# A two-layer decoder on eight cores: biases of the first attention on VectorE, key and value work moved into the first norm, small loads from GpSimd

## The chip, the cores and the metric

The kernel runs on the 8 cores of one Trainium2 chip, one sequence (100 positions, width 256) on each core. The cores don't exchange anything. The metric is the device time of the slowest core in microseconds; the median of several executions is compared.

## The reference, cut to what matters

```python
# x: (8, 100, 256), ctx: (8, 361, 256)
x = LN(x + attn0(x))
x = LN(x + xattn(x, ctx))
x = LN(x + moe(x))        # 8 experts of 352, top 2, and a shared expert of 704 (done as 2 more units)
x = LN(x + attn1(x)); x = LN(x + gelu(x @ ctx.T) @ ctx); x = LN(x + channel_mix(x))

def attn0(x):
    h = (x - mean) / sqrt(var + eps) * norm_w + norm_b
    q, k, v = split(h @ qkv_w.T + qkv_b)                # each (100, 256)
    w = softmax(q.T @ (k * float32(1 / sqrt(100))), -1) # over channels: (256, 256)
    return (w @ v.T).T @ proj_w.T + proj_b + x
def xattn(x, c):  # 16 heads of 16; a query sees the key of its own position and the 64 before it
    q, k, v = rope(x @ q_w.T + q_b) / 4, rope(c @ k_w.T + k_b), c @ v_w.T + v_b
    return softmax(masked(q @ k.T)) @ v @ o_w.T + o_b
```

All data are 32-bit floats. The expert weights are split into a high and a low part, and each expert product is done as three.

## The kernel before, in words

Every engine has its own queue, written out by hand in program order, and waits on semaphores that others raise. The first stages have no loop over rows: 100 rows fit on the 128 partitions, and the 256 channels are two chunks of 128 (`KC` = 2). A product of 32-bit floats is recorded as two matmul instructions, a transpose as one.

The order on TensorE is: nine warm-up matmuls of 512 columns (`keep_warm`, L400), the transposes of the normalized input (L374), the bias rows of q and k (`row_added`, L380: a matrix whose first row is one, times a matrix whose first row is the bias), the input doubled (`twice`, L412: the residual of the norm and of the attention in one product, into the bank `Y1`), the products of k and q with their weights, the bias row of the projection, the scores in two halves, the values, the first half of the second attention's keys (`keys1(0)`), the transposes of the exponentials, `keys1(1)`, the product with the values, the projection. Then comes the first norm. In its shadow TensorE does the second attention's values (with a bias row) and the bias of its queries; after it the transposes of the norm's output, the queries, the scores in four groups of four heads (`scores1`), transposes, values and the output projection, whose residual (L377) and bias row are two products into `Y2`. Then come the router and ten expert units `u` with gate, up and down products.

VectorE and ScalarE do the rest: the norm's statistics (L916, L921), ln and exp for the deviation (L732, L734), copies out of the banks, maxima and exponentials, k scaled (L954), q copied (L756), v with its bias (L762), the keys with their bias (L766), swapped for the rotation (L965). ScalarE sums the output weights' columns (L796), and GpSimd subtracts the mean from them (L712). Then ScalarE's queue holds the high parts of the expert weights of units 0 and 1 (`split_hi`, L739), and behind them the exponentials of the second attention (L805, L814). The other high parts are spread over the later stages by a table (`ACT_HI`); the low parts are on GpSimd (L719) and VectorE (L1011).

GpSimd fills constants, turns the keys of the second attention (L693 to L699, four instructions for each half; L699 makes a block matrix), splits the router's weights, subtracts the means, and then does its list of low parts.

Sync issues all loads of the first stages but two, in the order in which they are written: input, half of the q/k weights, the bias rows (after VectorE has cleared their tiles), v weights, context, key weights, projection, rotation table, query bias, query weights, value weights, output weights, identity, mask, router weights, and then twelve expert parts (`u_raw`, L307: 704 KB for gate and up, 384 KB for down). ScalarE issues the constants and the other half of the q/k weights.

## Time and profile before

| | us |
|---|---|
| median of 3 runs (lowest, highest) | 100.85 (100.46, 103.15) |
| the profiled execution, its own time | 101.2 |
| span of its slowest core (core 5), first to last instruction | 99.2 |
| spans of cores 0 to 7 | 97.1, 98.8, 99.1, 96.2, 96.7, 99.2, 97.1, 97.3 |
| busy on core 5: TensorE, VectorE, ScalarE, GpSimd | 88.2, 58.0, 61.3, 44.7 |

The profile is of one execution. Its time is 2.0 us longer than the span of the slowest core. Times in the rows below count from the first instruction of the core that they belong to.

### The profile page before, as it was taken

The page shows a single profiled execution, that of the slowest core. Times are in us where ns is not written, and L with a number is a line of the kernel's source. Part 1 is how long each engine was busy: PE and PEld are TensorE (multiplying, and loading weights), DVE is VectorE, ACT ScalarE, POOL GpSimd, SP SyncE. Part 2 cuts the span into 40 slices and gives each one's busy share as a digit, 9 for nine tenths or more (in the row PEclk, how much of TensorE's full clock was granted, in tenths as well). Part 3 has the DMA queues.
Part 4 walks back from the last instruction along what each step waited for, and adds up shares of the span by engine and source line. Part 5 has one row for each costly group of instructions (what it writes and reads, how often), then busy time and mean ns, then how long its engine had stood idle before and what let it go on. Part 6 is the DMA issues. An engine that isn't in the chain of part 4 may idle for free.

```text
span 99.2 us, 1604 instructions; the slowest of 8 cores (96.2 to 99.2 us)
## 1 busy us (share of the span) xinstructions
PE 88.2 (89%) x570; PEld 71.2 (72%) x570; DVE 58.0 (59%) x127; ACT 61.3 (62%) x131; POOL 44.7 (45%) x45
## 2 busy tenths in 40 slices
PE   6979999999999799999989999998899989995900
PEld 2256697795796499999969999996686764762600
DVE  5420144437762568939999989992326544636370
ACT  3310178498899699879859786547415422679640
POOL 3100008999999999999878993000000000000000
PEclk9999999999999999999999999999999999999999
DMA  2999899999999998899871899200000000000001
GB/s 43 158 279 269 254 280 279 329 313 349 322 277 329 300 274 244 254 307 294 339 258 5 250 256 357 76 7 0 0 0 7 0 0 0 0 0 0 0 0 41
DMA packets 7166, 16.74 MB, mean 169 GB/s; under 512 B 1248, under 2 KB 3061, under 8 KB 7160
## 3 DMA queue, kind: packets, MB, share of 16 engines
q1 hardware_dynamic: 6872, 16.32, 53.4%
q10 hardware_dynamic: 288, 0.34, 2.0%
q8 instruction: 4, 0.07, 0.3%
q14 instruction: 2, 0.02, 0.0%
HBM read 16.55 MB, written 0.10 MB: 168 GB/s over the span
## 4 chain that ended last, share of the span: by engine, by line
PE 73%; DVE 8%; ACT 7%; DMA 4%; issue 3%; SPq 1%; DVEq 0%
PE banks L364 48%; DMA row_qk<-in_bias_qk 4%; PE banks L380 3%; PE banks L553 3%; PE banks L477 3%; DVE stats L916 2%; ACT u_hi L739 2%; PE banks L636 2%; PE banks L377 2%; PE banks L482 2%; ACT lnv L732 2%; PE banks L652 1%; PE banks L505 1%; PE banks L662 1%; ACT rstd L734 1%
## 5 line engine op out<-in xcount | busy, mean ns | idle before, releaser
L719 POOL TENSOR_TENSOR u_lo<-u_raw,u_hi 128x704 fp32r<-128x704 f32 (+1 forms) x19 | 34.9, 1865 | 1.6 <-ACT u_hi L739 1.4
L739 ACT ACTIVATE u_hi<-u_raw 128x768 fp32r<-128x768 f32 (+1 forms) x18 | 18.7, 1079 | 0.0
L1011 DVE TENSOR_TENSOR u_lo<-u_raw,u_hi 128x768 fp32r<-128x768 f32 (+1 forms) x9 | 16.8, 1892 | 0.0
L364 PE MATMUL banks<-u_hi,x2T_hi 128*100 128x352 f32 x40 | 13.1, 328 | 0.0
L364 PE MATMUL banks<-u_hi,x2T_lo 128*100 128x352 f32 x40 | 12.9, 324 | 0.0
L364 PE MATMUL banks<-u_lo,x2T_hi 128*100 128x352 f32 x40 | 12.9, 323 | 0.0
L400 PE MATMUL banks<-warm 128*128 128x512 bf16 x30 | 10.1, 457 | 0.9 <-POOL epsb L679 0.9
L364 PE MATMUL banks<-u_hi,hidT_hi 128*100 128x256 f32 x30 | 9.1, 302 | 0.0
L364 PE MATMUL banks<-u_hi,hidT_lo 128*100 128x256 f32 x30 | 8.4, 281 | 0.0
L364 PE MATMUL banks<-u_lo,hidT_hi 128*100 128x256 f32 x30 | 8.4, 279 | 0.0
L854 ACT ACTIVATE hidT_hi<-banks 128x300 fp32r<-128x300 f32 x10 | 4.2, 422 | 5.6 <-PE banks L553 5.6
L1066 DVE SCALAR_TENSOR_TENSOR hid<-banks,wtm,sg 100x352 f32<-100x352 f32 x10 | 5.8, 578 | 2.3 <-PE banks L364 1.8
L400 PEld LDWEIGHTS banks<-warm 128*128 128x128 bf16 x30 | 3.3, 116 | 4.7 <-issue 2.3
L364 PEld LDWEIGHTS banks<-u_lo,x2T_hi 128*100 128x100 f32 x40 | 6.6, 165 | 0.0
L364 PEld LDWEIGHTS banks<-u_hi,x2T_lo 128*100 128x100 f32 x40 | 6.6, 165 | 0.0
L364 PEld LDWEIGHTS banks<-u_hi,x2T_hi 128*100 128x100 f32 x40 | 6.6, 164 | 0.0
L848 ACT ACTIVATE sg<-banks,rstd 100x352 f32<-100x352 f32 x10 | 5.5, 550 | 1.0 <-PE banks L364 0.9
L732 ACT ACTIVATE lnv<-mv,epsb 100x1 f32<-100x1 f32 x7 | 2.1, 297 | 5.9 <-DVE mv L921 5.9
L693 POOL TENSOR_TENSOR k1t<-k1p,rope 128x100 f32<-128x100 f32 x2 | 0.8, 394 | 10.8 <-ACT k1p L766 10.8
L364 PEld LDWEIGHTS banks<-u_hi,hidT_hi 128*100 128x100 f32 x30 | 4.9, 164 | 0.1
L364 PEld LDWEIGHTS banks<-u_lo,hidT_hi 128*100 128x100 f32 x30 | 5.0, 165 | 0.0
L1071 DVE TENSOR_TENSOR hidT_lo<-banks,hidT_hi 128x300 fp32r<-128x300 f32 x10 | 4.6, 464 | 0.5 <-ACT hidT_hi L854 0.2
(212 smaller groups left out, 183.5 us busy)
## 6 DMA issues: line engine op xcount, KB each, us to landing
u_raw<-in_units SPq DMA_DIRECT2D x10, 704.0 KB, 9.4
u_raw<-in_units SPq DMA_DIRECT2D x10, 384.0 KB, 13.7
wq<-in_wq SPq DMA_DIRECT2D x1, 512.0 KB, 16.8
wo<-in_wo SPq DMA_DIRECT2D x1, 512.0 KB, 6.8
cT<-in_cT SPq DMA_DIRECT2D x1, 261.0 KB, 6.2
qkv_w<-in_qk_w ACTq DMA_DIRECT2D x1, 256.0 KB, 4.5
qkv_w<-in_qk_w SPq DMA_DIRECT2D x1, 256.0 KB, 5.2
qkv_w<-in_v_w SPq DMA_DIRECT2D x1, 256.0 KB, 5.3
```

Of the source, the lines that this page charges most:

```text
L364: done = mm(dst, a, b, start=start and n == 0, stop=stop and n == len(pairs) - 1)
L380: mm(dst, first_row[:], row, start=start, stop=False)
L400: mm(IDLE[stage][:], warm[:].broadcast_to([P, P]), warm[:].broadcast_to([P, 512]), start=True, stop=True)
L477: mm(bank, q1r[:, c], k1blk[:, u], start=False, stop=True).then_inc(s1_ps, 1)
L719: G.tensor_tensor(u_lo[slot][:, piece], u_raw[slot][:, piece], u_hi[slot][:, piece].bitcast(F32), ALU.subtract).then_inc(u_split[part, u % ...
L732: A(lnv[0:S, n:n + 1], mv[0:S, n, 1:2], ACT.Ln, bias=epsb[0:S], scale=float(shrunk_by ** 2)).then_inc(ln_lg, 1)
L739: A(u_hi[u % SLOTS][:, cols], u_raw[u % SLOTS][:, cols], ACT.Copy).then_inc(u_split[part, u % SLOTS], 1)
L848: A(sg[0:S, u % 2], GATE[u % 2][0:S, 0:I], ACT.Silu, scale=rstd[0:S, 2:3]).then_inc(silu_ready, 1)
L854: A(hidT[0][:, u % 2], group(HIDT[u % 2][:, 0:IC * S]), ACT.Copy).then_inc(hidT_hi, 1)
L1011: V.tensor_tensor(u_lo[slot][:, cols], u_raw[slot][:, cols], u_hi[slot][:, cols].bitcast(F32), ALU.subtract).then_inc(u_split[part, u % SL ...
L1066: V.scalar_tensor_tensor(out=hid[0:S, u % 2, 0:I], in0=UP[u % 2][0:S, 0:I], scalar=wtm[0:S, w:w + 1], in1=sg[0:S, u % 2], op0=ALU.mult, op ...
L1071: V.tensor_tensor(hidT[1][:, u % 2], group(HIDT[u % 2][:, 0:IC * S]), hidT[0][:, u % 2].bitcast(F32), ALU.subtract).then_inc(hidT_lo, 1)
```

## The change

- The biases of q and k are no longer matmuls. ScalarE issues a load of both into 100 partitions behind its half of the q/k weights; VectorE scales the half of k, and adds them as it takes k and q out of the banks.
- The queries are computed in two halves of 128 channels; each half of the scores waits for its own. There are ten warm-up matmuls.
- The bias of the projection is loaded into row 100 of the input's tile, and `twice` gets a row of ones: doubled input and bias are one product. In the same way the output bias goes into row 100 of `X[2]`, with `once`; ScalarE subtracts its mean and issues the copy of the row.
- The first half of the second attention's keys is split around the transposes of the exponentials; the second half comes after the projection, and ScalarE takes it out behind the norm's deviation.
- VectorE takes the first attention's values out, instead of ScalarE, and the second attention's values, with a bias loaded into 100 partitions; the two copies of the turned exponentials change engines.
- The norm's transposes are replaced by a product: the input without its mean (`less_mean`) times a diagonal of the deviations (`spread`).
- GpSimd issues six loads: the projection's bias, rotation table, query bias, value bias, mask (one quarter, which the matmul reads four times) and router weights. The 16-bit identity is made there.
- The output weights' means are subtracted on ScalarE, ahead of the expert splits.

The diff without the renamed semaphores and tiles:

```diff
@@ -308,23 +311,14 @@
             sp.dma_start(qkv_w[:, 1, 0:2 * D], I_["qk_w"][:, 1]).then_inc(ld_q, 16)
-            sp.wait_ge(cleared, 1)
-            load(row_qk[0:1], "bias_qk", ld_bqk)
-            sp.wait_ge(cleared, 2)
-            load(row_all[0:1], "bias_all", ld_b)
             load(qkv_w[:, :, 2 * D:3 * D], "v_w", ld_v)
...
             load(proj_w[:], "proj_w", ld_pw)
-            load(rope[:], "rope", ld_rope)
-            sp.wait_ge(cleared, 3)
-            load(rows[0:1], "rows", ld_rows)
+            sp.dma_start(row_o[0:1], I_["bias_all"][:, ALL_O:ALL_O + D]).then_inc(ld_bo, 16)
             sp.dma_start(xq_w[:, :, 0:D], I_["xq_w"][:, :, 0:D]).then_inc(ld_xq, 16)
...
             load(xo_w[:], "xo_w", ld_o)
-            load(identb[:], "identb", ld_mask)
-            load(maskb[0:S], "maskb", ld_mask)
-            load(gate_w[:], "gate_w", ld_mask)
             for part, u in FIRST_LOADS:
@@ -351,7 +345,8 @@
             sp.wait_ge(stored, 16)
-        LD_Q, LD_K, LD_MASK, LD_L1, LD_F, LD_R = [16 * n for n in (2, 2, 3, 4, 3, 3)]
+        READY_TWICE, READY_IDENTB, READY_ONCE, READY_GATE, READY_OM = 2, 4, 5, 7, 8
+        LD_Q, LD_K, LD_MASK, LD_L1, LD_F, LD_R = [16 * n for n in (2, 2, 2, 4, 3, 3)]
@@ -401,43 +396,38 @@
             pe.wait_ge(filled, SET_WARM)
-            keep_warm(0, 9)
+            keep_warm(0, 10)
             pe.wait_ge(ld_c, 16)
             to_channels(0, X[1])
-            pe.wait_ge(filled, SET_ONES)
-            pe.wait_ge(ld_bqk, 16)
-            for i in range(2):
-                row_added(QK0[i][0:S, 0:D], row_qk[:, i * D:(i + 1) * D], True)
-            pe.wait_ge(twice_ready, 1)
-            mm(Y1[0:S, 0:D], twice[0:S], X[0][0:S], start=True, stop=False)
+            pe.wait_ge(prepared, READY_TWICE)
+            pe.wait_ge(ld_bp, 16)
+            mm(Y1[0:S, 0:D], twice[0:S + 1], X[0][0:S + 1], start=True, stop=False)
             pe.wait_ge(ld_q, LD_Q)
...
             pe.wait_ge(xT_dve, 1)
-            for i in (1, 0):
-                product(QK0[i][0:S, 0:D], [(xT[:, k], qkv_w[:, k, i * D:(i + 1) * D]) for k in range(KC)],
-                        start=False).then_inc(qk0_ps, 1)
-            pe.wait_ge(ld_b, 16)
-            row_added(Y1[0:S, 0:D], row_all[:, ALL_PROJ:ALL_PROJ + D], False)
-            pe.wait_ge(q0_ready, 1)
-            pe.wait_ge(k0_ready, 1)
+            product(K0[0:S, 0:D], [(xT[:, k], qkv_w[:, k, D:2 * D]) for k in range(KC)]).then_inc(k0_ps, 1)
+            for c in range(KC):
+                product(Q0[c][0:S, 0:P], [(xT[:, k], qkv_w[:, k, chunk(c)]) for k in range(KC)]).then_inc(q0_ps, 1)
+            pe.wait_ge(k0_ready, 2)
             for q in range(KC):
+                pe.wait_ge(q0_ready, q + 1)
                 product(S0[q][:, 0:D], [(q0[0:S, chunk(q)], k0[0:S])]).then_inc(s0_ps, 1)
...
                 product(V0[:, m * S:(m + 1) * S], [(qkv_w[:, k, v], xT[:, k]) for k in range(KC)]).then_inc(v0_ps, 1)
-            pe.wait_ge(ld_k, LD_K)
-            keys1(0)
...
                 done.then_inc(e0T_ps, 1)
-            keys1(1)
+                if q == 0:
+                    pe.wait_ge(ld_k, LD_K)
+                done = mm(K1P[0][:, 0:S], xk_w[:, q, chunk(0)], cT[:, q, 0:S], start=(q == 0), stop=(q == KC - 1))
+            done.then_inc(k1_ps, 1)
             pe.wait_ge(v0_ready, KC)
             for q in range(KC):
-                pe.wait_ge(e0T_ready_act if q else e0T_ready_dve, 1)
+                pe.wait_ge(e0T_ready_dve if q else e0T_ready_act, 1)
                 product(A0T[q][:, 0:S], [(e0T[:, k, chunk(q)], v0T[:, k]) for k in range(KC)]).then_inc(a0T_ps, 1)
@@ -446,12 +436,16 @@
+            keys1(1)
             pe.wait_ge(ld_xv, 16)
-            row_added(V1P[0:S, 0:D], row_all[:, ALL_V:ALL_V + D], True)
-            product(V1P[0:S, 0:D], [(cT[:, k, 0:S], xv_w[:, k]) for k in range(KC)], start=False).then_inc(v1_ps, 1)
+            product(V1P[0:S, 0:D], [(cT[:, k, 0:S], xv_w[:, k]) for k in range(KC)]).then_inc(v1_ps, 1)
+            pe.wait_ge(filled, SET_ONES)
             pe.wait_ge(ld_rows, 16)
             query_rows(0)
-            to_channels(1, X[2])
+            pe.wait_ge(ln_less, 1)
+            pe.wait_ge(spread_ready, 1)
+            for k in range(KC):
+                product(XT[1][k][:, 0:S], [(less_mean[0:S, chunk(k)], spread[0:S])]).then_inc(xT_ps, 1)
             query_rows(1)
@@ -469,9 +463,10 @@
                     pe.wait_ge(v1_ready, 1)
+                    pe.wait_ge(prepared, READY_IDENTB)
                 elif u >= 2:
                     pe.wait_ge(k1_copied, u - 1)
-                mm(bank, identb[0:S, 0:S], maskb[0:S], start=True, stop=False)
+                mm(group(bank), identb[0:S, 0:S], maskb[0:S].unsqueeze(1).broadcast_to([S, QH, S]), start=True, stop=False)
                 pe.wait_ge(q1_ready, c + 1)
@@ -507,9 +502,10 @@
             transposes(E1T[0], 0, s1_exp, e1T_ps)
-            residual(Y2[0:S, 0:D], X[2][0:S])
-            pe.wait_ge(xo_centred, 1)
-            row_added(Y2[0:S, 0:D], row_all[:, ALL_O:ALL_O + D], False)
+            pe.wait_ge(prepared, READY_ONCE)
+            pe.wait_ge(ln_out, 2)
+            pe.wait_ge(ld_bo, 32)
+            mm(Y2[0:S, 0:D], once[0:S + 1], X[2][0:S + 1], start=True, stop=False)
             transposes(E1T[1], 1, s1_exp, e1T_ps)
@@ -532,7 +528,7 @@
             keep_warm(2, 1)
-            pe.wait_ge(gate_split, 2)
+            pe.wait_ge(prepared, READY_GATE)
             pe.wait_ge(x2_hi, KC)
@@ -675,15 +671,31 @@
             G = nc.gpsimd
+            def pool_load(dst, src, done):
+                G.dma_start(dst, src).then_inc(done, 16)
...
             G.memset(epsb[:], EPS).then_inc(filled, 1)
+            G.memset(twice[:], 1.0).then_inc(prepared, 1)
+            pool_load(X[0][S:S + 1], I_["bias_all"][:, ALL_PROJ:ALL_PROJ + D], ld_bp)
+            pool.wait_ge(ld_c, 16)
+            pool.wait_ge(prepared, 1)
+            G.tensor_scalar(twice[0:S], ident[0:S, 0:S], 2.0, None, ALU.mult).then_inc(prepared, 1)
+            pool_load(rope[:], I_["rope"], ld_rope)
+            pool.wait_ge(cleared, 1)
+            pool_load(rows[0:1], I_["rows"], ld_rows)
+            pool_load(bias_v[0:S], I_["bias_all"][:, ALL_V:ALL_V + D].broadcast_to([S, D]), ld_bv)
+            pool_load(maskb[0:S], I_["maskb"][:, 0:S], ld_mask)
+            pool_load(gate_w[:], I_["gate_w"], ld_mask)
             G.memset(first_row[:], 0.0).then_inc(filled, 1)
...
             G.memset(hid[0:S, :, I:IC * P], 0.0).then_inc(filled, 1)
-            pool.wait_ge(ld_c, 16)
-            G.tensor_scalar(twice[0:S], ident[0:S, 0:S], 2.0, None, ALU.mult).then_inc(twice_ready, 1)
+            G.memset(once[:], 1.0).then_inc(prepared, 1)
+            G.tensor_copy(identb[:], ident).then_inc(prepared, 1)
+            pool.wait_ge(prepared, 3)
+            G.tensor_copy(once[0:S], ident[0:S, 0:S]).then_inc(prepared, 1)
@@ -700,16 +712,11 @@
             pool.wait_ge(ld_mask, LD_MASK)
-            G.tensor_copy(gateT[0][:], gate_w[:]).then_inc(gate_split, 1)
-            pool.wait_ge(gate_split, 1)
-            G.tensor_tensor(gateT[1][:], gate_w[:], gateT[0][:].bitcast(F32), ALU.subtract).then_inc(gate_split, 1)
...
-            G.tensor_scalar(om[:], mu[:], -1.0, 1.0, ALU.mult, ALU.add).then_inc(om_ready, 1)
-            for c in range(KC + 1):
-                pool.wait_ge(xo_means, c + 1)
-                weights = xo_w[:, c - 1] if c else row_all[0:1, ALL_O:ALL_O + D]
-                mean = centre[:, c - 1:c] if c else centre[0:1, KC:]
-                G.tensor_scalar(weights, weights, mean, None, ALU.add).then_inc(xo_centred, 1)
+            G.tensor_copy(gateT[0][:], gate_w[:]).then_inc(prepared, 1)
+            pool.wait_ge(prepared, 6)
+            G.tensor_tensor(gateT[1][:], gate_w[:], gateT[0][:].bitcast(F32), ALU.subtract).then_inc(prepared, 1)
...
+            G.tensor_scalar(om[:], mu[:], -1.0, 1.0, ALU.mult, ALU.add).then_inc(prepared, 1)
             for part, u in POOL_LO:
@@ -746,29 +753,23 @@
             nc.scalar.dma_start(qkv_w[:, 0, 0:2 * D], I_["qk_w"][:, 0]).then_inc(ld_q, 16)
+            nc.scalar.dma_start(bias_qk[0:S], I_["bias_qk"].broadcast_to([S, 2 * D])).then_inc(ld_bqk, 16)
             nc.scalar.preload_act_table_set("natural_log_exp_and_others")
...
             A(xT[:, 0], XT[0][0][:, 0:S], ACT.Identity, bias=col(COL_B, 0), scale=col(COL_W, 0)).then_inc(xT_act, 1)
-            act.wait_ge(qk0_ps, 2)
-            A(q0[0:S], QK0[0][0:S, 0:D], ACT.Copy).then_inc(q0_ready, 1)
             for q in range(KC):
...
                 A(e0[:, q], S0[q][:, 0:D], ACT.Exp, bias=max0[:, q:q + 1], accum_out=sum0[:, q:q + 1]).then_inc(s0_exp, 1)
-            act.wait_ge(v0_ps, KC)
-            for m in range(KC):
-                A(v0T[:, m], V0[:, m * S:(m + 1) * S], ACT.Identity, bias=col(COL_V, m)).then_inc(v0_ready, 1)
...
+            act.wait_ge(e0T_ps, 1)
+            A(e0T[:, :, chunk(0)], E0T[0][:, 0:KC * P].rearrange("p (k q) -> p k q", k=KC), ACT.Copy).then_inc(e0T_ready_act, 1)
             keys1_copied(0)
-            act.wait_ge(e0T_ps, 2)
-            A(e0T[:, :, chunk(1)], E0T[1][:, 0:KC * P].rearrange("p (k q) -> p k q", k=KC), ACT.Copy).then_inc(e0T_ready_act, 1)
-            keys1_copied(1)
             act.wait_ge(a0T_ps, 1)
@@ -777,12 +778,14 @@
             scratch = e[:].rearrange("p g h s -> p (g h s)")
-            bias_o = row_all[0:1, ALL_O:ALL_O + D]
-            act.wait_ge(ld_b, 16)
-            A(unused_copy[0:1], bias_o, ACT.Copy, scale=-1.0 / D, accum_out=centre[0:1, KC:]).then_inc(xo_means, 1)
+            act.wait_ge(ld_bo, 16)
+            A(unused_copy[0:1], row_o[0:1], ACT.Copy, scale=-1.0 / D, accum_out=centre[0:1, KC:]).then_inc(xo_means, 1)
+            act.wait_ge(xo_means, 1)
+            A(row_o[0:1], row_o[0:1], ACT.Identity, bias=centre[0:1, KC:]).then_inc(xo_centred, 1)
             inverse_deviation(1)
-            act.wait_ge(v1_ps, 1)
-            A(v1a[0:S, :, 0:D0], V1P[0:S, 0:D].rearrange("p (h d) -> p h d", d=D0), ACT.Copy).then_inc(v1_ready, 1)
+            act.wait_ge(xo_centred, 1)
+            nc.scalar.dma_start(X[2][S:S + 1], row_o[0:1]).then_inc(ld_bo, 16)
+            keys1_copied(1)
@@ -795,7 +798,9 @@
                   accum_out=centre[:, c:c + 1]).then_inc(xo_means, 1)
-            act.wait_ge(xo_means, KC + 1)
+            for c in range(KC):
+                act.wait_ge(xo_means, c + 2)
+                A(xo_w[:, c], xo_w[:, c], ACT.Identity, bias=centre[:, c:c + 1]).then_inc(xo_centred, 1)
             split_hi("gu", 0)
@@ -941,8 +946,6 @@
-            V.memset(row_qk[:], 0.0).then_inc(cleared, 1)
-            V.memset(row_all[:], 0.0).then_inc(cleared, 1)
             V.memset(rows[:], 0.0).then_inc(cleared, 1)
@@ -950,13 +953,23 @@
             V.tensor_scalar(xT[:, 1], XT[0][1][:, 0:S], col(COL_W, 1), col(COL_B, 1), ALU.mult, ALU.add).then_inc(xT_dve, 1)
-            dve.wait_ge(qk0_ps, 1)
-            V.tensor_scalar_mul(k0[0:S], QK0[1][0:S, 0:D], SCALE0).then_inc(k0_ready, 1)
+            dve.wait_ge(ld_bqk, 16)
+            V.tensor_scalar_mul(bias_qk[0:S, D:2 * D], bias_qk[0:S, D:2 * D], SCALE0).then_inc(k0_ready, 1)
+            dve.wait_ge(k0_ready, 1)
+            dve.wait_ge(k0_ps, 1)
+            V.scalar_tensor_tensor(out=k0[0:S], in0=K0[0:S, 0:D], scalar=SCALE0, in1=bias_qk[0:S, D:2 * D],
+                                   op0=ALU.mult, op1=ALU.add).then_inc(k0_ready, 1)
+            for c in range(KC):
+                dve.wait_ge(q0_ps, c + 1)
+                V.tensor_tensor(q0[0:S, chunk(c)], Q0[c][0:S, 0:P], bias_qk[0:S, chunk(c)], ALU.add).then_inc(q0_ready, 1)
             for q in range(KC):
...
                 V.tensor_reduce(max0[:, q:q + 1], S0[q][:, 0:D], X_AXIS, ALU.max, negate=True).then_inc(s0_max, 1)
-            dve.wait_ge(e0T_ps, 1)
-            V.tensor_copy(e0T[:, :, chunk(0)], E0T[0][:, 0:KC * P].rearrange("p (k q) -> p k q", k=KC)).then_inc(e0T_ready_dve, 1)
+            dve.wait_ge(v0_ps, KC)
+            for m in range(KC):
+                V.tensor_scalar(v0T[:, m], V0[:, m * S:(m + 1) * S], col(COL_V, m), None, ALU.add).then_inc(v0_ready, 1)
+            dve.wait_ge(e0T_ps, 2)
+            V.tensor_copy(e0T[:, :, chunk(1)], E0T[1][:, 0:KC * P].rearrange("p (k q) -> p k q", k=KC)).then_inc(e0T_ready_dve, 1)
             dve.wait_ge(s0_exp, 2)
@@ -966,14 +979,22 @@
             keys1_swapped(0)
-            keys1_swapped(1)
             dve.wait_ge(s0_inv, 1)
...
             statistics(1)
-            normalized(1)
+            without_mean(1)
+            dve.wait_ge(ln_rs, 2)
+            V.tensor_scalar_mul(spread[0:S], ident[0:S, 0:S], rstd[0:S, 1:2]).then_inc(spread_ready, 1)
+            dve.wait_ge(ln_less, 1)
+            V.tensor_scalar_mul(X[2][0:S], less_mean[0:S], rstd[0:S, 1:2]).then_inc(ln_out, 1)
             chunk_copied(1, 1)
+            keys1_swapped(1)
+            dve.wait_ge(ld_bv, 16)
+            dve.wait_ge(v1_ps, 1)
+            V.tensor_tensor(v1a[0:S, :, 0:D0], V1P[0:S, 0:D].rearrange("p (h d) -> p h d", d=D0),
+                            bias_v[0:S].rearrange("p (h d) -> p h d", d=D0), ALU.add).then_inc(v1_ready, 1)
             dve.wait_ge(ld_rope, 16)
```

## Rows read from the trace of the kernel before

**Rows 1.** Spans of the cores: span, mean granted TensorE clock

```profile
core 3: 96.2 us, clock 0.985
...
core 5: 99.2 us, clock 0.999
```

**Rows 2.** The chain that ended last, core 5: start us, us, what

```profile
1.61 4.40 DMA row_qk<-in_bias_qk
...
6.14 2.00 PE banks L380 x4
...
8.99 2.43 PE banks L364 x8
...
11.90 2.45 PE banks L364 x16
...
14.78 1.50 PE banks L364 x12
...
17.48 0.44 DVE stats L916
...
33.94 4.60 PE banks L364 x30
...
68.47 0.02 issue
```

**Rows 3.** The same chain on core 3

```profile
6.81 1.73 PE banks L364 x8
...
31.17 4.60 PE banks L364 x30
...
65.58 0.02 issue
```

**Rows 4.** TensorE's timeline on core 5: start, us, instruction [idle before it <-releaser]

```profile
0.89 4.02 PE L400 MATMUL banks<-warm 128*128 128x512 bf16 x9 [0.89 <-POOL epsb L679]
...
5.31 0.57 PE L374 MATMUL banks<-consts,x 100*128 100x100 f32 x2 [0.40 <-DVE x L925]
...
6.14 2.00 PE L380 MATMUL banks<-row_qk,first_row 128*100 128x256 f32 x4 [0.26 <-DMA row_qk<-in_bias_qk]
```

**Rows 5.** TensorE's timeline on core 3

```profile
5.15 0.36 PE L374 MATMUL banks<-consts,x 100*128 100x100 f32 x2 [0.28 <-DVE x L925]
...
5.35 1.03 PE L380 MATMUL banks<-row_qk,first_row 128*100 128x256 f32 x4
```

**Rows 6.** VectorE on core 5, the key of the first attention

```profile
10.60 0.43 DVE L954 TENSOR_SCALAR k<-banks 100x256 f32<-100x256 f32 x1 [4.22 <-PE banks L364]
```

**Rows 7.** ScalarE's timeline on core 3 around the first expert weight splits

```profile
20.21 1.38 ACT L739 ACTIVATE u_hi<-u_raw 128x1408 fp32r<-128x1408 f32 x1 [0.98 <-DMA u_raw<-in_units]
...
21.50 1.03 ACT L805 ACTIVATE e<-banks,maxs 100x100 f32<-100x100 f32 x4
```

**Rows 8.** ScalarE's timeline on core 2, the same stretch

```profile
20.78 2.65 ACT L739 ACTIVATE u_hi<-u_raw 128x1408 fp32r<-128x1408 f32 x2
...
23.69 1.05 ACT L805 ACTIVATE e<-banks,maxs 100x100 f32<-100x100 f32 x4 [0.26 <-DVE maxs L987]
```

**Rows 9.** Core 1, the load of expert 1's gate and up weights alone, issued at 10.2

```profile
L307 SPq DMA_DIRECT2D u_raw<-in_units x1: 429/429/429, 10.2 to 10.2; - x1
...
DMA to landing us min/median/max: 11.4/11.4/11.4
```

**Rows 10.** Core 2, the load of the second half of the q/k weights alone

```profile
L310 SPq DMA_DIRECT2D qkv_w<-in_qk_w x1: 360/360/360, 1.2 to 1.2; - x1
...
DMA to landing us min/median/max: 6.1/6.1/6.1
```

**Rows 11.** Stretches of core 1: PE, PEld, DVE, ACT, POOL busy, PEclk, DMA share, GB/s

```profile
5.00:7.50 2.50, 1.71 (x6) 1.02 (x6) 0.38 (x1) 0.43 (x1) 0.00 (x0) 1.00 0.76 201
...
10.00:12.50 2.50, 2.46 (x12) 1.71 (x11) 0.57 (x2) 0.38 (x1) 0.00 (x0) 1.00 0.97 251
```

**Rows 12.** The page's groups: GpSimd's first key product

```profile
L693 POOL TENSOR_TENSOR k1t<-k1p,rope 128x100 f32<-128x100 f32 x2 | 0.8, 394 | 10.8 <-ACT k1p L766 10.8
```

29 lines of the change are left out of this document (16 added, 13 removed).

## The prediction

> **What bounds the kernel now.** I read the spans of the cores first: the slowest core sets the time, core 5 with 99.2 us, while core 3 needs 96.2 [rows 1]. Then the chain of work that ended last, on both. From the router to the last expert the two are alike: core 5 goes from 33.94 to 68.47, that is 34.5 us, core 3 from 31.17 to 65.58, 34.4 us [rows 2, 3]. So a core that comes to the experts early keeps what it has won, at least down to a start at 31.2, and the whole difference arises before. That stretch is the one to forecast.
>
> In it core 5 waits for the q/k bias until 6.0, then runs on TensorE almost without a gap: four bias matmuls for 2.00 us, the q/k products from 8.99 for 2.43, the scores from 11.90, and the first norm's statistics at 17.48 [rows 2]. The timeline shows why it is late: the warm-up matmuls stop at 4.91, TensorE idles 0.40 before the transposes and 0.26 before the bias matmuls, and those four need 2.00 us [rows 4]. On core 3 the idle gap is 0.28, and the same four take 1.03 [rows 5]: the ratio of 2.4 to 1.2 GHz, although the granted clock reads 1.00 in these stretches [rows 11]. The slow half of the cores thus does its bias and q/k matmuls at the lower level.
>
> The second thing to see is ScalarE on core 3. Its two first expert weight splits (L739) stand ahead of the attention exponentials (L805) in its queue. The second one waits 0.98 us for its DMA, starts at 20.21, and the exponentials start at 21.50 [rows 7]. On core 2 the same pair starts at 20.78 with no wait, and the exponentials are released by VectorE at 23.69 [rows 8]. So core 3, the fastest, already stands at the arrival of expert 1's weights. On core 1 that load is issued at 10.2 and takes 11.4, so it lands at 21.6 [rows 9].
>
> **The change part by part.** *Bias matmuls gone, biases on VectorE.* Four matmuls leave TensorE ahead of q/k (2.00 at the low level, 1.03 at the high one [rows 2, 5]), and the wait for a one-row load with them. TensorE then waits for the q/k weights instead, so far hidden: on core 2 the second half is issued at 1.2 and takes 6.1, so it lands at 7.3 [rows 10]. Another 200 KB (the bias for 100 rows) now travels behind the first half on ScalarE's queue; at the 201 GB/s of core 1 in that stretch [rows 11] this is 1.0 us if shared fully, nothing if it only fills gaps. K starts between 6.5 and 8.3, I take 7.3. Four matmuls of the key product at 0.22 (1.73 for eight [rows 3]) are 0.9, the first query half is four at 0.125 (1.50 for twelve [rows 2]), 0.5; VectorE's add of half a query is some 0.3 (0.43 for 256 columns [rows 6]), 0.15 for the hand-overs: scores start at 7.3 + 1.85 = 9.15 instead of 11.90, a gain of 2.7. The key's add (0.43) runs beside the query halves; the scaling of its bias (at most 0.43) is hidden if that bias lands by 7.5. If TensorE stays at the low level, the products cost 1.3 more and the gain is 1.4. I take the high level: a tenth warm-up matmul (0.43) fills the 0.40 gap, and the doubled-input matmul follows the transposes at once if its row, loaded from GpSimd, is there by 5.9.
>
> *Loads from GpSimd.* The trace before has none. Nearest rows: half a weight on the other queues in 6.1 at most [rows 10]; at the short end nothing, as GpSimd sits idle 10.8 us before its first key product [rows 12]. Six issues and the fill work have to fit in that gap; a bit under 1.8 us for each costs nothing. I take no cost. The 16-bit identity and a second ones matrix are made in the same gap; the mask matmul reads one quarter four times, at the old 400 columns.
>
> *Second keys moved into the norm, value copies to VectorE.* Between the first transposes and the value product TensorE no longer runs four key matmuls (4 x 0.125 = 0.5 [rows 2]). VectorE takes over two value copies of at most 0.43 each [rows 6], behind the two maxima, and its later copy of the turned weights ends 0.1 later than TensorE would be. Gain 0.4, bounds 0 and 0.5. GpSimd's second key block ends about 2 us later against the norm than now, some 0.8 before the third score matmul wants it.
>
> *Norm without X.* The mean is subtracted while ScalarE forms the deviation; a 100x100 scaling then replaces the 256-wide one, but two transposes become four matmuls, 0.25 more, and VectorE still writes X ahead of its half of the copy. Gain 0.1, bounds -0.3 and +0.3. ScalarE's extra DMA issue (some 0.4, as its others) holds its second key bias and its half of the copy, which are due just then; the row it sends has 6.7 us, from about 19.2 to 25.9 on core 5's clock, until TensorE wants it, more than the 6.1 of [rows 10].
>
> *Output weights centred on ScalarE.* Two more activations, 0.5 us, in front of the weight splits; they cost nothing where the splits wait anyway, 0.25 otherwise. The output bias matmuls go away (two at 0.21, 0.43), but ScalarE has to keep up. Gain 0.35, bounds 0 and 0.45.
>
> **Where the gains go.** The front gains 2.7 + 0.4 + 0.1 = 3.2 on cores 1, 2 and 5, so VectorE would release the exponentials at 23.69 - 3.2 = 20.5. The splits do not allow it: with the load landing at 21.6 on core 1 and 1.29 from a split's start to the exponentials (20.21 to 21.50 [rows 7]), they start at 22.9. This is the next limit. The load stream is full for most of this time, and issuing earlier does not make it land earlier; the new loads carry 300 KB more (a bias of 2 KB and one of 1 KB for 100 rows each) and 90 less (identity, three quarters of the mask). Effect on the landing between -0.8 (gaps filled: the share was 0.76 on core 1 [rows 11]) and +0.8; I take 0. Behind the exponentials core 3 needs 31.17 - 21.50 = 9.67 to the experts [rows 3, 7]; the saved bias matmuls make it 9.3. Experts start at 22.9 + 9.3 = 32.2, on core 5 now at 33.94: 1.75 us gained. Span 99.2 - 1.75 = 97.45; around it the profiled execution has 2.0 (101.2), which makes 99.4; the median of the runs is 0.35 below the profiled one, so 99.05, say 99.0.
>
> The Trainium skill, DMA: Bandwidth & Descriptors, section Issuing engines are not separate DMA queues, says that loads started from Sync, ScalarE and GpSimd run on the same 16 DMA engines and interleave, so that more issuers save only issue time. This speaks against the change, and is the second rival below. For a load from GpSimd the same page (Anatomy of one DMA) has about 2.0 us plus the bytes; an estimate by it puts the 1 KB row at 3.2 us if issued at 1.2, in time, and the sum stays.
>
> **The rivals.**
> 1. *The added bytes push the weights.* 210 KB at the 251 GB/s of core 1 [rows 11] are 0.8 us on the second load: exponentials at 23.7, time 99.8. For: the load engines' share is 0.97 on core 1 from 10 us. Against: 0.76 before that [rows 11].
> 2. *The weights are earlier, or core 1's late load was chance.* If the last of the eight lands at 20.6, between core 3 and core 1, or at 21.6 less the 0.8 of gaps filled, the time is 98.0. Below this the front limits too: with K at 8.3 the exponentials are released at 21.5. For: the landing on core 3 was 20.2 [rows 7].
> 3. *Nothing won.* TensorE, idle for 1 to 2 us while it waits for the exponentials, or for the one-row load at 6 to 8 us, runs at the low level again; one more stretch like rows 4 against rows 5 costs 1 to 1.5 us: 100.4.
> 4. *Slower: GpSimd's issues.* If one issue holds GpSimd for 2.9 us or more, six take 17.4; with a start at 1.0, 1.0 for the fill work and 2.8 for the first key block the block is ready after 22.2, where the scores now start. At 3.5 us an issue it is ready at 25.8, the experts start 3.6 later than now, less the 0.9 won behind the scores, and the time is 103.5. For: no row prices such an issue. Against: ScalarE and Sync need 0.4 for theirs. The point is 2.9 us for an issue.
> 5. *The change doesn't do what it says*, q/k waiting for the broadcast bias instead: it binds when that lands 0.5 later than the weights; hidden again under the weight limit down to a landing at 9.5, so it is in 3.
>
> **How the numbers follow.** Forecast 99.0 with 0.36; rival 1 at 99.8, 0.19; rival 2 at 98.0, 0.22; rival 3 at 100.4, 0.14; rival 4, 0.09. 2% of 100.85 is 2.0 us (about what a measurement of this kernel can tell from no change), so faster is below 98.8: rival 2 and a good half of the forecast's lower side, 0.42. Slower is rival 4, 0.09, the rest 0.49. Range: 97.4 (rival 2 with the norm's and the weights' best bounds) to 101.0 (rival 3 with the worse ends).
>
> **What would show it.** Right: no core with bias-length matmuls at half rate after 7 us; scores from about 9.2; on the slowest cores the second L739 split waits for its DMA and the exponentials wait for it, not for VectorE; experts from about 32.2 and 34.5 us long. Wrong: scores later than 10.5 on any core; experts longer than 35 us; the weights landing a microsecond off; GpSimd's issues over 2 us; time outside the span other than 2.0.

## The result and the profile after

| | us |
|---|---|
| after, median of 4 runs (lowest, highest) | 103.42 (103.07, 104.77) |
| before, 4 runs on the same chip | 100.66 (99.57, 103.15) |
| ratio, 95% interval | 1.029 (1.021 to 1.037) |
| the profiled execution of after; span of its slowest core | 103.39; 101.2 |

The change made the kernel 2.9% slower. I forecast 99.0 with a range up to 101.0, and gave slower a chance of 0.09. In some executions the cores of one die have a lower clock and the time is some per cent longer; the ratios here and below leave these out, so that they can differ from the quotient of the medians, and where too few others were left, none is given. The spans and clocks of the eight cores, two of them shown ([rows 1] before):

```profile
core 1: 97.2 us, clock 0.999
core 2: 101.2 us, clock 0.957
```

The chain that ended last on core 2 (start us, us, what) answers to [rows 2]:

```profile
1.68 8.57 DMA bias_qk<-in_bias_qk
10.28 0.30 DVE bias_qk L957
...
11.37 3.71 PE banks L359 x12
...
23.15 0.38 DVE q1t L1001
23.55 1.11 DVE q1r L1003
...
36.44 4.60 PE banks L359 x30
...
70.73 0.02 issue
```

The reader sees three things. TensorE's scores wait for the broadcast bias; twelve matmuls of scores and values take 3.71 us, where sixteen (the same and four of the second attention's keys) took 2.45 [rows 2]; and an addition of VectorE, `q1r`, has come into the chain with 1.11 us.

Split by stage, core 2 of after against core 5 of before: scores start at 11.37 instead of 11.90 (-0.53). From there to the norm's statistics (19.16; before 17.48) it takes 7.79 instead of 5.58 (+2.21). From there to the first maxima of the cross-attention (25.66; before 23.05), 6.50 instead of 5.57 (+0.93). From there to the experts, 10.78 instead of 10.89 (-0.11). The sum is the +2.50 between 33.94 and 36.44. The experts themselves take 34.29 (34.5 before). The borders of these stretches, two lines of core 2 of after and one of core 5 of before (its statistics at 17.48 are in [rows 2]):

```profile
19.16 0.43 DVE L921 BATCH_NORM_STATS2 stats<-banks 100x6 f32<-100x256 f32 x1 [0.77 <-PE banks L436]
25.66 0.57 DVE L1008 TENSOR_REDUCE maxs<-banks 100x4 f32<-100x400 f32 x1 [0.43 <-PE banks L472]
```

```profile
23.05 0.57 DVE L987 TENSOR_REDUCE maxs<-banks 100x4 f32<-100x400 f32 x1 [0.18 <-PE banks L477]
```

TensorE's timeline on core 2 [rows 4 and 5 before]:

```profile
5.13 0.36 PE L369 MATMUL banks<-consts,x 100*128 100x100 f32 x2 [0.52 <-DVE x L930]
6.08 0.65 PE L404 MATMUL banks<-x,twice 101*100 101x256 f32 x2 [0.59 <-DMA x<-in_bias_all]
6.57 1.90 PE L359 MATMUL banks<-qkv_w,xT 128*100 128x256 f32 x12
11.37 2.04 PE L359 MATMUL banks<-k,q 100*128 100x256 f32 x4 [2.91 <-DVE q L964]
```

So q and k are ready on TensorE by 8.5. The twelve products took 1.90 us on cores 1, 2 and 5, but 2.90 to 3.40 on the other five, where TensorE was at its lower level. Core 3:

```profile
7.78 3.40 PE L359 MATMUL banks<-qkv_w,xT 128*100 128x256 f32 x12
```

On core 2 the engine then idles for 2.91 us, and its clock falls, as the page's row of granted clocks shows (40 slices of 2.5 us; DMA share and GB/s below it):

```profile
PEclk9999555999999999999999999999999999999996
DMA  2988999999999974998995698500000000000001
GB/s 44 237 118 218 322 305 301 307 319 368 346 309 279 302 233 103 296 251 257 287 281 232 176 294 263 201 2 0 0 0 6 0 0 0 0 0 0 0 0 40
```

Between 10 and 17 us the grant is the lower of the two levels, 1.2 GHz; the four matmuls of the scores take 2.04 us there and 1.10 on the cores that ran them at the higher one (0, 1, 4, 6 and 7). The third slice (5.0 to 7.6 us) is the clue: the DMA engines are busy for 0.8 or more of it and move 118 GB/s. From 5 to 8 us core 2 moves 132 GB/s at a share of 0.88; before, it was 290 at 1.00 (columns as in [rows 11], first after, then before):

```profile
5.00:8.00 3.00, 2.28 (x14) 1.85 (x15) 0.38 (x1) 0.43 (x1) 2.94 (x11) 1.00 0.88 132
```

```profile
5.00:8.00 3.00, 2.38 (x7) 1.59 (x8) 0.71 (x2) 0.43 (x1) 0.00 (x0) 1.00 1.00 290
```

Every core of after has one such dip: cores 0, 2, 5 and 6 move 132 to 148 GB/s from 5 to 8 us, cores 1, 3, 4 and 7 move 113 to 149 from 10 to 12. Before, the eight cores moved 177 to 337 from 5 to 8.

VectorE, GpSimd, the 1 KB row that GpSimd loads and the second half of the q/k weights, on cores 5, 5, 4 and 4:

```profile
10.48 0.30 DVE L957 TENSOR_SCALAR bias_qk<-bias_qk 100x256 f32<-100x256 f32 x1 [4.27 <-DMA bias_qk<-in_bias_qk]
...
22.62 1.10 DVE L1003 TENSOR_TENSOR q1r<-q1t 128x100 f32<-128x100 f32 x1
...
24.03 0.26 DVE L1003 TENSOR_TENSOR q1r<-q1t 128x100 f32<-128x100 f32 x1
```

```profile
22.08 1.52 POOL L711 TENSOR_TENSOR k1blk<-k1r,consts 128x800 f32<-128x800 f32 x1
```

```profile
L675 POOL DMA_DIRECT2D x<-in_bias_all x1: 696/696/696, 1.3 to 1.3; - x1
...
DMA to landing us min/median/max: 6.6/6.6/6.6
```

```profile
L313 SPq DMA_DIRECT2D qkv_w<-in_qk_w x1: 363/363/363, 1.2 to 1.2; - x1
...
DMA to landing us min/median/max: 6.5/6.5/6.5
```

The first `q1r` (1.10) starts inside GpSimd's `k1blk` (22.08 to 23.60) and ends 0.12 us after it; the second, behind it, takes 0.26. Before, both took 0.26, clear of any block; the first of them on core 5:

```profile
21.78 0.26 DVE L982 TENSOR_TENSOR q1r<-q1t 128x100 f32<-128x100 f32 x1
```

The row is issued at 1.3 and lands 4.6 to 6.6 us later (core 4: 7.9); the doubled input's product stands ahead of q and k in TensorE's queue and waits for it. But the weights of q and k land at 5.8 to 7.7, so the row is the last to come by only 0.1 to 0.2 us on every core. What the product adds at the head of the queue is that, and its own time: 0.5 us at the higher level, 0.9 at the lower.

Three suspects, then: **A**, the broadcast loads; **F**, the product that waits for GpSimd's row at the head of TensorE's queue; **D**, the second key block, which now holds up VectorE. **G** is what TensorE's clock makes of the waits. **B** is that GpSimd issues loads at all.

### The profile page after: what moved, and what is told of

Its sections match the earlier page's. It is cut to its first block, busy times and chain, and to the rows that moved or that the text cites. A ratio compares the mean times of both kernels' runs of the same rounds, so it can differ in the third digit from the quotient of the medians.

```text
span 101.2 us, 1607 instructions; the slowest of 8 cores (97.2 to 101.2 us)
## 1 busy us (share of the span) xinstructions
PE 86.6 (86%) x563; PEld 71.4 (71%) x567; DVE 58.2 (58%) x133; ACT 61.3 (61%) x130; POOL 46.4 (46%) x52
## 4 chain that ended last, share of the span: by engine, by line
PE 69%; DVE 9%; DMA 8%; ACT 6%; issue 3%; ACTq 1%; DVEq 0%
PE banks L359 47%; DMA bias_qk<-in_bias_qk 8%; PE banks L472 3%; PE banks L549 3%; PE banks L632 2%; DVE stats L921 2%; PE banks L477 2%; ACT u_hi L746 2%; PE banks L372 1%; PE banks L648 1%; PE banks L500 1%; ACT lnv L739 1%; DVE q1r L1003 1%; PE banks L658 1%; PE banks L667 1%
## 5 line engine op out<-in xcount | busy, mean ns | idle before, releaser
L1032 DVE TENSOR_TENSOR u_lo<-u_raw,u_hi 128x768 fp32r<-128x768 f32 (+1 forms) x9 | 16.2, 1821 | 0.0
L359 PE MATMUL banks<-u_hi,x2T_hi 128*100 128x352 f32 x40 | 13.1, 328 | 0.0
L395 PE MATMUL banks<-warm 128*128 128x512 bf16 x27 | 8.6, 441 | 1.0 <-POOL epsb L678 0.9
L705 POOL TENSOR_TENSOR k1t<-k1p,rope 128x100 f32<-128x100 f32 x2 | 0.8, 398 | 10.2 <-ACT k1p L768 10.2
L765 ACT ACTIVATE e<-banks,max 128x256 f32<-128x256 f32 x2 | 0.9, 474 | 7.4 <-DVE max L967 7.4
## 6 DMA issues: line engine op xcount, KB each, us to landing
wq<-in_wq SPq DMA_DIRECT2D x1, 512.0 KB, 14.5
qkv_w<-in_v_w SPq DMA_DIRECT2D x1, 256.0 KB, 10.4
```

The lines of the kernel that those rows point to most:

```text
L359: done = mm(dst, a, b, start=start and n == 0, stop=stop and n == len(pairs) - 1)
L395: mm(IDLE[stage][:], warm[:].broadcast_to([P, P]), warm[:].broadcast_to([P, 512]), start=True, stop=True)
L1032: V.tensor_tensor(u_lo[slot][:, cols], u_raw[slot][:, cols], u_hi[slot][:, cols].bitcast(F32), ALU.subtract).then_inc(u_split[part, u % SL ...
```

## The experiments

Ratios are to the kernel before, run on the same chip between them. The 16 kernels ran on four chips, four on each, and the kernel before differs by 1 to 2% from chip to chip (on the first it spread from 99.6 to 104.5). So small differences of time are read within a group of four, and the stages from the traces; the four ratios of the first group, with that spread beside them, are weak evidence by themselves.

**First four: which load.**

```
e1: - nc.scalar.dma_start(bias_qk[0:S], ...)       + V.memset(bias_qk[:], 0.0)
e2: "bias_qk" and "bias_v" laid out as 100 rows; same bytes, same tiles, no broadcast
e3: the six pool_load(...) back to sp.dma_start(...), at the places of before
e4: before.py + nc.scalar.dma_start(bias_qk[0:S], I_["bias_qk"].broadcast_to([S, 2 * D])), read by nobody
```

> The changed kernel without the 200 KB broadcast load of the q and k biases: VectorE adds zeros from a cleared tile instead (the bias of the first attention's queries and keys is left out). Theory A, the broadcast load is what costs: nothing in the first 12 us lands late, GB/s at 5 to 10 us is back at 250 or more from 104 to 160, the first scores start near 9.2 us (core 2: 11.37 after), the 10.4 us to landing of v_w falls to the 5.3 of before, and the time is 98.5 to 100.5 us. Theory B, the loads issued by GpSimd cost: scores start near 9.2 us, but v_w still takes 9 us or more to land, experts start past 34, and the time is 101.5 to 103. Theory C, the moved key work and the weaker norm cost: v_w lands early but experts still start at 34 or later.

> The changed kernel, the same 200 KB and 100 KB of bias tiles into the same partitions, but read from 100 different rows of memory instead of 100 times from one row. If reading one row again and again is what is slow, the bias of q and k lands by 6.5 to 7.5 us instead of 10.3 to 10.8, GB/s between 5 and 10 us is 230 or more, and the time is within 1 us of the kernel without the load (98.5 to 101). If the number of bytes or of packets is what costs, the load still lands after 9.5 us and the time stays at 102.5 to 104.

> The changed kernel with the six loads that GpSimd issues put back on the Sync queue, at the places they had before (the broadcast of the values' bias behind the rows). If GpSimd's loads are the cause (B): v_w and xk_w land 5 to 6 us after issue, time 99.5 to 101.5. If the broadcast of the q and k biases is the cause (A): it still lands after 9.5 us, scores start past 11 us, and the time is 102.5 to 105, since Sync then has more to issue.

> The kernel before with one thing added: the 200 KB broadcast load of the q and k biases on ScalarE's queue behind the weights, into a tile that nobody reads. A: alone it slows every load issued after 2 us: v_w, xk_w and the rows land 2 to 5 us later, GB/s at 5 to 10 us falls below 200, and the kernel is 1.5 to 4 us slower (102 to 104.5). C or B: 200 KB more at some 250 GB/s are 0.8 us of transfer, mostly hidden: 100.5 to 101.5.

| | median us | before | ratio |
|---|---|---|---|
| e1 no bias load | 101.92 | 102.75 | 0.989 (0.980 to 0.999) |
| e2 hundred rows | 102.88 | 102.75 | no interval |
| e3 loads from Sync | 104.15 | 102.75 | 1.015 (1.008 to 1.021) |
| e4 before, plus the load | 103.06 | 102.75 | 1.008 (1.002 to 1.015) |

Windows of core 2 in e2, of core 4 in e4 and of core 0 in e1 (the last two columns are DMA share and GB/s):

```profile
5.00:8.00 3.00, 0.54 (x3) 0.38 (x4) 0.38 (x1) 0.43 (x1) 2.81 (x11) 0.93 0.86 229
```

```profile
5.00:8.00 3.00, 2.88 (x12) 2.29 (x13) 0.38 (x1) 0.43 (x1) 0.00 (x0) 1.00 0.51 83
```

```profile
10.00:12.00 2.00, 2.00 (x10) 1.75 (x9) 0.98 (x3) 0.00 (x0) 0.00 (x0) 0.50 1.06 113
```

Where a tile is filled by 100 reads of one row, the rate is 83 to 149 GB/s on the cores that it hits; where the same bytes come from 100 rows, it is 229 on core 2 and 191 to 279 on all eight from 5 to 8 us. In e4 nobody reads the tile, and yet the values' weights land 8.5 us after issue on core 4 (5.7 before), and on core 3 the bias matmuls of before wait until 8.00 instead of 5.35. It hits about half of the cores at a time: core 2 of e4 stays at 244 GB/s. In e1 only the values' bias is still broadcast, from GpSimd: five cores have their dip at 10 to 12 us instead (113 to 149 GB/s). So the slow thing is the broadcast from one row, whoever issues it. B as the main cause falls: in e3, with nothing issued by GpSimd, keys come at 9.0 to 11.4 us, and two cores move 78 and 79 GB/s from 5 to 8.

None of e1, e2 and e4 did all that A said. The times were 101.92 (expected by A 98.5 to 100.5), 102.88 (98.5 to 101), and for e4 0.8% above the kernel before (0.2 to 1.5%), where A had 1.5 to 4 us: the loads were late as it said, but with nobody waiting for the tile itself that cost little. In e2 the bias still lands later than the 6.5 to 7.5 expected, at 8.0 to 9.4, as VectorE's wait on core 2 shows:

```profile
8.39 0.29 DVE L957 TENSOR_SCALAR bias_qk<-bias_qk 100x256 f32<-100x256 f32 x1 [2.56 <-DMA bias_qk<-in_bias_qk]
```

And in e1, with no bias to wait for, five cores have their keys only at 10.0 to 11.0, the others at 8.0. On core 2 of e1 TensorE shows a part of it; this is F:

```profile
7.45 0.98 PE L404 MATMUL banks<-x,twice 101*100 101x256 f32 x2 [1.51 <-DMA x<-in_bias_all]
8.22 3.30 PE L359 MATMUL banks<-qkv_w,xT 128*100 128x256 f32 x12
```

The same twelve products take 1.95 us on core 7, where the row was there at 5.4. The row landed at 7.3 on core 2, but the weights of q and k at 7.1: most of the 1.51 us would have been idle without the row too. The product itself takes 0.8 us there, and the twelve behind it run at the lower level.

**Second four: keys, row, and a first repair.**

```
e5: after, keys1_copied(1) ahead of inverse_deviation(1) on ScalarE,
    keys1_swapped(1) ahead of X[2] on VectorE
e6: after, keys1(1), keys1_copied(1), keys1_swapped(1) where they stood before
e7: e1, and mm(Y1, twice, X[0]) behind the products of v_w instead of ahead of q and k
e8: biases as one-partition matmuls behind the products (first_row[0:1] x bias_qk[0:1]),
    ScalarE copies q, Y1 as e7, keys as e5, rope by Sync
```

> The changed kernel with the work on the second keys kept in the norm, but earlier: ScalarE copies them ahead of the two steps that lead to rstd, VectorE shuffles them ahead of writing the normed tile. Theory D, GpSimd's 1.52 us that spreads the keys into blocks (17.74 to 19.26 in the run without the bias load) holds up VectorE's sum of the turned queries, which reads two tiles that are not in PSUM: the spreading now ends by 18.2 on that scale, the sum takes 0.26 us instead of 1.10, and from the statistics of the norm to the first maxima of the cross-attention 5.6 to 5.75 us pass instead of 6.49. Rival E, the sum is slow for a reason of its own (its operands, the rope load): it stays at 1.1 and the stage at 6.4 or more.

> The changed kernel with the second keys (their product on TensorE, ScalarE's copy, VectorE's shuffle) back in the first attention, where they stood before. D: the sum of the turned queries takes 0.26 us, the stretch from the norm's statistics to the first maxima 5.55 to 5.7 us (6.49 after, 5.56 before), and the stretch from the first attention's maxima to the norm's statistics grows back from 4.38 to about 4.8 us. So the moved product wins 0.45 and costs 0.9. E: the sum stays at 1.1.

> The run without the bias load once more (q and k biases of the first attention left out), and the doubled input's product, which waits for the 1 KB row that GpSimd loads, moved behind the product of the values. Theory F, that product at the head of TensorE's queue held up q and k on the cores where the row landed 5.9 to 6.8 us after its issue, and the idle time took the clock with it: now TensorE is at the q and k products by 6.3 to 7.0 on every core, keys are copied by 8.3 us on all but one or two cores (8.0 on three cores and 10.0 to 11.0 on five without this), and the slowest core is 1 to 2.5 us faster, time 99.0 to 100.8 against 100.8 to 102.2 with the product in front. If the row was not the cause, the weights or the clock were: keys stay at 10 us on half of the cores and the time at 101 to 102.

> Everything computed, and four parts of the change undone or moved. The biases of q, k and the cross-attention's values come from single rows again, added by TensorE, now as the last term of each product instead of the first; the doubled input's product stands behind the values' product; the rope load is back on Sync; the second keys' copy and shuffle stand early in the norm. If A, D and F are the causes and add up: 200 and 100 KB of broadcast loads are gone, keys are copied by 9.0 us on most cores, first maxima of the cross-attention at 19.5 to 21 us, time 98.0 to 100.0, so 1 to 2.5 us under the kernel before. If the low TensorE clock in the first 10 us sets the time by itself, it stays within 1% of the kernel before.

| | median us | before | ratio |
|---|---|---|---|
| e5 keys early (one run) | 103.35 | 101.76 | |
| e6 keys back (one run) | 106.74 | 101.76 | |
| e7 row behind, no bias | 101.86 | 101.76 | 1.004 (0.995 to 1.013) |
| e8 one-partition rows | 105.89 | 101.76 | no interval |

D is shown. GpSimd and VectorE on core 3 of e5:

```profile
21.00 1.52 POOL L711 TENSOR_TENSOR k1blk<-k1r,consts 128x800 f32<-128x800 f32 x1
```

```profile
22.62 0.26 DVE L1003 TENSOR_TENSOR q1r<-q1t 128x100 f32<-128x100 f32 x1
```

The block ends at 22.52, `q1r` starts at 22.62 and takes 0.26; so it does on all cores of e5 and on seven of e6. The eighth is core 5 of e6: late by its loads, both `q1r` meet GpSimd's low part of an expert weight (from 23.26 on) and take 1.53 and 1.34 us. From statistics to maxima five cores of e5 and six of e6 need 5.65 to 5.75 us, instead of 6.49 (the rest wait for loads). The times stay bad, as both kept the broadcasts: in e6 core 5 waits for the values' weights, and the chain of core 7 for those of the keys, which need 14.5 us instead of 5.4:

```profile
2.92 14.53 DMA xk_w<-in_xk_w
```

F is shown in part: in e7 keys come at 7.6 to 8.3 us on seven cores (9.3 on one), and the norm's statistics at 13.9 to 14.6 instead of the 13.9 to 17.4 of e1 (16.0 on the last). But not all of this is the move: the weights of q and k also landed earlier in e7 (6.0 to 7.0 us; 5.3 to 8.0 in e1, on another chip), and seven cores, instead of three, ran their products at the higher level. The time did not follow; core 0 then waits for the weights of the second attention's values, with the values' bias broadcast beside them:

```profile
4.98 11.17 DMA xv_w<-in_xv_w
```

e8 missed (98.0 to 100.0 expected). Its keys are there at 8.3 to 10.4, but on four cores the grant then stayed at 0.50 for 7 to 10 us. Timeline and a window of core 5:

```profile
8.07 0.67 PE L377 MATMUL banks<-bias_qk,first_row 1*100 1x256 f32 x2
8.68 1.08 PE L361 MATMUL banks<-qkv_w,xT 128*100 128x128 f32 x4
```

```profile
11.00:13.00 2.00, 2.00 (x7) 1.37 (x6) 0.00 (x0) 0.28 (x1) 0.00 (x0) 0.50 1.03 274
```

A fifth, core 4, has no record of its grant before 17.0, and the profile prints 1.00 there, yet its scores take 2.08 us as on the four. A pair of one-partition matmuls costs 0.61 from its start to the next start, a pair of 128-partition ones of the same width 0.43 at the higher level. That the clock fell because of them was not shown: e8 differs from e11 below in more than that.

**Third four: the clock, and all three mended.**

```
e9:  after, keep_warm("bias", 11) between the q/k products and the scores
e10: e2 + e5 + the moved Y1 product of e7; all computed
e11: as e8, but biases as in before: 128-partition row matmuls ahead of the products, q whole
e12: before, its Y1 product and bias row behind keys1(0)
```

> The changed kernel with 11 products of the warm-up kind (0.21 us each at the high level, 2.4 us in all) behind the q and k products, where TensorE waits for the broadcast biases. Theory G, a part of the loss is TensorE's clock, which was granted 0.50 from 10.9 to 16.8 us on the core with the longest wait: with the wait filled the clock stays at 1.00 there, from the maxima of the first attention to the norm's statistics it takes 4.4 us instead of 6.56 and 5.95 (two slowest cores), and the kernel is 1 to 2 us faster than after, 101.4 to 102.5. Rival: the clock falls only because of what comes later, and the products on top delay the scores on the cores whose biases land early: 103.4 or more.

> The changed kernel, all computed, with the three causes mended and the change otherwise kept: bias tiles read from 100 rows of memory, the doubled input's product behind the values' product, the second keys' copy and shuffle early in the norm. By the terms so far: the bias tile still lands at 8.0 to 9.4 us, so keys are ready at 8.6 to 9.9 on all cores instead of 8.3 to 11.1; the norm to maxima stretch is 5.7 instead of 6.49; together 101.0 less 0.8 less 0.5: 100.0 to 101.5, level with the kernel before. If the causes don't add up: 102 or more.

> Everything computed. Biases of q, k and the cross-attention's values by 128-partition products of a cleared tile with one row, ahead of the products, as in the kernel before; no broadcast load; queries whole and copied by ScalarE; the doubled input's product behind the values'; second keys early in the norm; rope by Sync; the rest as changed. Against the run with one-partition rows behind the products, whose clock fell: keys at 7.5 to 8.5 us on cores where the row lands by 6.2, maxima to statistics 4.8 us (0.43 of it the moved product), statistics to maxima 5.7 us; slowest core's experts 1 us earlier than in the kernel before, time 98.5 to 100.3. If the low clock comes by itself at 7 us on some cores, 101 to 103.

> The kernel before with one step moved: the doubled input's product and its bias row (0.85 + 0.43 us on the cores at the lower rate, 0.43 + 0.43 on the others, ahead of the scores) go behind the first keys' product, where TensorE waits for the exponentials. If that wait (0.4 to 0.5 us) hides them: keys and scores 0.8 to 1.3 us earlier, maxima to statistics 0.4 to 0.8 longer, time 0.2 to 0.8 under the kernel before. If the product at the head kept TensorE busy and so its clock up, the clock falls now and the kernel is 0.5 us or more slower.

| | median us | before | ratio |
|---|---|---|---|
| e9 kept warm | 106.12 | 101.22 | 1.049 (1.041 to 1.056) |
| e10 three mends | 101.28 | 101.22 | 0.996 (0.990 to 1.003) |
| e11 rows in front | 100.16 | 101.22 | 0.984 (0.976 to 0.991) |
| e12 row behind in before | 102.25 | 101.22 | no interval |

e9: both theories had a part. With the wait filled, every core needs 4.39 us from maxima to statistics (6.56 and 5.95 on the two slowest of after), and the grant on core 5 is 1.00 from 13 to 15 us instead of 0.50. So G is right as a mechanism. But on core 4, whose 1 KB row landed at 8.4 and whose q/k products ran at the lower level, the eleven products took 2.9 us of the chain, from 13.1; the kernel is further behind than after was (1.049 against 1.029). A wait of uneven length is not filled by a fixed number of matmuls.

e10 brings the whole loss back. e11 is 1.6% faster than the kernel before (0.9 to 2.4% by the interval, from four executions between 99.34 and 101.82): its slowest core has a span of 97.4 us, and starts the experts at 32.44. This is the version to keep.

In e10 another load shows itself, the row that ScalarE sends into `X[2]`. On core 6 it took 8.2 us, and TensorE waited for it:

```profile
24.00 0.65 PE L508 MATMUL banks<-x,once 101*100 101x256 f32 x2 [0.85 <-DMA x<-row_o]
```

The kernel after comes to this point at 24.2 us at the earliest and never waits for it; e2, e5, e6, e10, e14 and e16 do on some cores, longest on core 2 of e2, its slowest, with 1.49 us. e12 gained nothing for certain: the moved pair and its bias row were not hidden, maxima to statistics went from 4.84 to 5.71 us, all of the 0.87 that they need.

**Last four: one cause left in at a time**, on one chip.

```
e13: after again    e14: e5 + e7's move (A left in)
e15: e2 + e7's move (D left in)    e16: e2 + e5 (F left in)
```

> The changed kernel as it is, on the same chip as the three that follow. Every theory: 1.02 to 1.035 of the kernel before.

> The doubled input's product behind the values' product and the second keys early; both bias tiles still broadcast from one row. If the broadcast carries most of the loss (A): the keys still wait until 8 to 10.8 us, 1.5 to 2.5% slower than before. If each of the three carries a third: 0.5 to 1%.

> Bias tiles from 100 rows and the doubled input's product behind; the second keys as changed. The sum of the turned queries is 1.10 us again on every core, so this is 0.6 to 0.9 us slower than with all three mended (0.996 of before): 1.003 to 1.008.

> Bias tiles from 100 rows and the second keys early; the doubled input's product at the head of TensorE's queue as changed, waiting for GpSimd's 1 KB row. If that wait and the idle time it makes count (F): row landings 5.0 to 7.2 us after issue, keys at 9 to 10.8 on half of the cores, 1.5 us slower than with all three mended: 1.005 to 1.015. If the bias tile, landing at 8 to 9.4, sets the time anyway: 0.996 to 1.002.

| | median us | before | ratio |
|---|---|---|---|
| e13 after | 104.29 | 101.77 | 1.028 (1.022 to 1.033) |
| e14 A left in | 103.98 | 101.77 | 1.023 (1.016 to 1.030) |
| e15 D left in | 102.20 | 101.77 | 1.004 (0.999 to 1.009) |
| e16 F left in | 101.83 | 101.77 | 1.003 (0.999 to 1.007) |

The broadcasts alone keep 2.3 of 2.8%. Each of the other two is 0.6 to 0.8% above e10, which ran on another chip, with intervals that overlap, so that in time neither D nor F is shown; e16 came out between what F and its rival expected. By the stages, D is 0.85 us of some 100 wherever it is in the chain. The parts do not add, since cores differ in what is late. In e14 A works in both its ways: the bias is there only at 9.9 to 10.9 us on five cores, and the keys' weights land up to 14.2 us after their issue (5.7 at most before).

## Why the prediction was wrong

- **K start: right on six cores. q/k products: wrong on five.** K was taken 7.3 in 6.5 to 8.3; TensorE is at q and k from 6.57 on core 2 and 7.36 on core 5. It is outside on cores 4 and 7 (9.03 and 8.83), where the weights landed at 7.7 and 7.6 and the doubled input's product then took 0.9. The products were taken at the high level; cores 0, 3, 4, 6 and 7 did them at the low one, in 2.90 to 3.40 us instead of 1.90.
- **The broadcast bias: this step failed.** I wrote "hidden if that bias lands by 7.5", and priced the 200 KB at their bytes, 1.0 us. It landed at 7.9 to 10.8, and scores on core 2 start at 11.37, not 9.15. The mechanism was my rival 5, but I folded it into rival 3, at no loss, because I saw a late bias only as a wait. I had no row for a load that reads one memory row again and again, and bounded it by rows of ordinary loads. Only core 1 has its scores by 9.15 (9.03); the sign of being wrong, scores later than 10.5, shows on the other seven (10.98 to 12.18). The measured price has two parts: its own landing, 6.2 to 9.1 us from issue, and a stretch of 113 to 149 GB/s in which everything behind it is late; the values' weights took 10.4 us to landing on core 2 instead of 5.6.
- **The clock: seen, put on the wrong side.** I took the high level for granted once the bias matmuls were gone, and priced the other case at 1.3 us on the q/k products. On core 2 these ran at the high level, and it lost 2.7 us further on: from its scores to the norm's statistics it needs 7.79, core 0, at the high level there, 5.09. The level fell for the scores, the values and the transposes behind them. The prediction also says that the granted clock "reads 1.00" where the bias matmuls of before ran at half rate [rows 11]: the record of core 1 begins only at 9.8 us, and the profile prints 1.00 where it has no record.
- **The one-row load from GpSimd: wrong.** Wanted by 5.9, it came at 5.9 to 7.9, 4.6 to 6.6 us after its issue. The Trainium skill, DMA: Bandwidth & Descriptors, section Anatomy of one DMA, has about 2.0 us plus the bytes for such a load, which gave my estimate of a landing at 3.2; here the measurement decides. What I did not price is its place at the head of TensorE's queue.
- **GpSimd's issues: right.** 0.52 to 0.70 us each, six of them; rival 4 had wanted 2.9. The kernel became slower by something that I had as no mechanism of its own, and that its 103.42 lies near the 103.5 of this rival is chance.
- **Keys and value copies: the gain right** (4.84 to 4.39 us from maxima to statistics, 0.45; taken 0.4), **the price missed.** I had written that the second block would end "some 0.8 before the third score matmul wants it" and looked at no one but its reader. At the same time comes VectorE's addition, which it stretches from 0.26 to 1.10: +0.85, twice the gain. The Trainium skill, SBUF — State Buffer, section Who interferes with whom, says that a VectorE instruction with two inputs in SBUF contends with a GpSimd instruction that reads SBUF, for a pair of ports that is an exclusive lock. The trace agrees: `q1r`, with both inputs in SBUF, ends just behind the block, and `q1t`, with one input in PSUM, takes 0.37 beside the block, as before. The rule speaks against this change, and I had not weighed it.
- **Norm without X: right within its bounds.** From statistics to the first `q1t` 3.99 us instead of 3.90, -0.09; taken +0.1 in -0.3 to +0.3.
- **Output weights: mis-sized.** From maxima to the next statistics 9.88 instead of 9.98, 0.10 instead of 0.35. For the row that ScalarE sends, 6.7 us were held to be enough by a row of 6.1; so they were in after, but it took 8.2 us on core 6 of e10.
- **The weight limit: not reached by the slowest cores.** On core 2 of after both splits run without a wait (below), although expert 1's weights landed at 20.2 to 23.3 on the eight cores, later than the 19.6 to 21.6 of before. Cores 3 and 7 waited 0.74 and 0.15 for them, and lost nothing by it behind the maxima (9.87 and 9.88). In e11 they land at 18.8 to 19.8 and no split waits, though the maxima come at 20.1 on core 4. So the landing of core 1 [rows 9], on which the sum's last step rests, was the late end. But the limit is real: on core 6 of e7, with its maxima at 20.93, the second split waited 1.22 us, the exponentials started at 23.21, and the way to the next statistics took 10.80 instead of 9.88. What the prediction cites on loads that interleave it ties to its second rival; it bears on the first.

```profile
23.05 2.63 ACT L746 ACTIVATE u_hi<-u_raw 128x1408 fp32r<-128x1408 f32 x2
```

- **Experts and the rest: right.** 34.29 us for the experts (34.5 taken), 2.2 outside the span (2.0).
